# Layer norms and ball projection per group of four graphs, in a fully written-out slot schedule

**Profile.** One profiled execution on the slowest core, in us unless ns is written; L12 is line 12 of the kernel. 1 busy time (PEld: TensorE's weight loads), 2 busy tenths in 40 slices (PEclk: granted clock), 3 DMA queues, 4 the chain that ended last, 5 costly groups with the idle time before them and its releaser, 6 DMA issues.

```text
span 1105.2 us, 21371 instructions
## 1 busy us (share of the span) xinstructions
PE 976.6 (88%) x6252; PEld 609.8 (55%) x6252; DVE 859.1 (78%) x2390; ACT 879.2 (80%) x1969; POOL 746.4 (68%) x843
## 2 busy tenths in 40 slices
PE   3469979999999998999999998999999999999454
PEld 2334535565656575565556574565656575556353
DVE  4437587779898887889798887889898888875644
ACT  4488869988989897988899887988989897867342
POOL 3466757768687865878587875878687864855341
PEclk9569999999999999999999999999999999999768
DMA  4064228322734347332734347332735233432001
GB/s 117 10 145 94 49 49 200 81 46 41 175 72 107 58 98 134 96 68 49 174 68 106 59 99 134 87 77 45 175 68 112 52 85 80 105 68 68 19 29 39
DMA packets 238160, 95.03 MB, mean 86 GB/s; under 512 B 174416, under 2 KB 225744, under 8 KB 238032
## 3 DMA queue, kind: packets, MB, share of 16 engines
q1 hardware_dynamic: 236576, 92.77, 37.7%
q10 hardware_dynamic: 1456, 0.72, 0.2%
HBM read 17.90 MB, written 8.39 MB: 24 GB/s over the span
## 4 chain that ended last, share of the span: by engine, by line
PE 46%; POOL 22%; issue 14%; DVE 9%; ACT 7%; DMA 1%; SPq 1%; POOLq 1%; DVEq 0%; ACTq 0%
POOL d_s L481 6%; POOL hs_st L532 3%; PE p_agg L995 3%; PE p_r L978 3%; PE p_n L974 3%; PE p_n L975 3%; PE p_n L978 3%; PE p_z L978 3%; PE p_z L974 3%; PE p_z L975 3%; PE p_a L1034 3%; PE p_r L974 3%; PE p_r L975 3%; PE p_b L1052 3%; PE p_b L1053 3%
## 5 line engine op out<-in xcount | busy, mean ns | idle before, releaser
L532 POOL TENSOR_TENSOR hs_st<-h_st,hs_st 128x512 f16<-128x512 f32 x128 | 149.1, 1165 | 152.5 <-ACT hs_st L641 151.1
L481 POOL TENSOR_TENSOR d_s<-h_st,c_s 128x512 f32<-128x512 f32 x128 | 163.8, 1280 | 62.7 <-ACT c_s L648 62.2
L749 DVE SCALAR_TENSOR_TENSOR p_n<-p_n,bias_hn,r_s 128x512 f32<-128x512 f32 x160 | 120.8, 755 | 90.5 <-ACT r_s L580 78.8
L625 ACT ACTIVATE p_z<-p_z,bias_rz,down 128x512 f32<-128x512 f32 x160 | 119.5, 747 | 41.4 <-PE p_z L978 41.2
L580 ACT ACTIVATE r_s<-p_r,bias_rz,down 128x512 f32<-128x512 f32 x160 | 123.9, 774 | 22.9 <-PE p_r L978 22.8
L756 DVE TENSOR_TENSOR p_z<-p_z,d_s 128x512 f32<-128x512 f32 x160 | 111.1, 694 | 39.5 <-POOL d_s L481 39.2
L573 ACT ACTIVATE res<-res,ln 128x128 f32<-128x128 f32 x256 | 104.9, 485 | 25.9 <-POOL ln L527 16.6
L648 ACT ACTIVATE c_s<-p_n,bi,down 128x512 f32<-128x512 f32 x160 | 123.0, 769 | 1.8 <-PE p_n L978 1.7
L763 DVE TENSOR_TENSOR agg_lo<-p_agg,agg_hi 128x512 f16<-128x512 f32 x160 | 108.9, 681 | 9.0 <-ACT agg_hi L594 9.0
L760 DVE TENSOR_TENSOR h_st<-p_z,c_s 128x512 f32<-128x512 f32 x160 | 110.7, 692 | 5.5
L594 ACT ACTIVATE agg_hi<-p_agg 128x512 f16<-128x512 f32 x160 | 94.6, 591 | 16.6 <-PE p_agg L995 15.2
(11 more groups left out here) (207 smaller groups left out, 2863.9 us busy)
## 6 DMA issues: line engine op xcount, KB each, us to landing
x_in<-in_x_dram SPq DMA_DIRECT2D x32, 256.0 KB, 4.1
adj_in<-in_adj_dram SPq DMA_DIRECT2D x32, 256.0 KB, 3.9
adjT_mid<-adjT_pre SPq DMA_DIRECT2D x32, 256.0 KB, 3.3
x_post<-x_pre SPq DMA_DIRECT2D x32, 256.0 KB, 2.5
adjT_post<-adjT_mid SPq DMA_DIRECT2D x32, 256.0 KB, 3.5
out_dram<-v SPq DMA_DIRECT2D x32, 256.0 KB, 2.5
n_st<-hs_st SPq DMA_TRANSPOSE x128, 3.1
hs_first<-n_first SPq DMA_TRANSPOSE x32, 4.1
```

Of the source, the lines that this page charges most:

```text
L481: pool.tensor_tensor(d_s[:, u % 2], h_old[:, u % G], c_s[:, u % 2], ALU.subtract).then_inc(d_ready, 1)
L532: pool.tensor_tensor(hs_st[:, u % G, 1], h_st[:, u % G], hs_st[:, u % G, 0], ALU.subtract)\
L625: act.activation(p_zg[t % 2][:, :], p_zg[t % 2][:, :], ACT.Sigmoid, bias=bias_rz[:, 1:2], scale=down[:, 1:2]).then_inc(z_ready, 1)
L749: dve.scalar_tensor_tensor(out=p_n[t % 2][:, :], in0=p_n[t % 2][:, :], scalar=bias_hn[:, 0:1], in1=r_s[:, t % 2], op0=ALU.add, op1=ALU.mul ...
```

**Timings so far.**

| | before |
|---|---|
| median of 3 runs | 1108.66 us (1108.02 to 1111.62) |
| profiled execution | 1107.04 us, span 1105.2 us |
| TensorE matmul (PE) busy | 976.6 us, 88% |
| VectorE (DVE) busy | 859.1 us, 78% |
| ScalarE (ACT) busy | 879.2 us, 80% |
| GpSimd (POOL) busy | 746.4 us, 68% |
| chain that ended last | PE 46%, POOL 22%, issue 14%, DVE 9%, ACT 7% |

**Computes.**

```python
x = layernorm(x + project(expmap0(adj @ logmap0(x))))      # L0: norms, artanh, tanh, ball of radius 0.996
h = x                                                      # L1: gated graph network, five steps
for l in range(5):
    agg = (adj != 0).T @ (h @ weight[l])
    gi, gh = agg @ w_ih.T + b_ih, h @ w_hh.T + b_hh
    r, z = sigmoid(gi_r + gh_r), sigmoid(gi_z + gh_z)
    n = tanh(gi_n + r * gh_n)
    h = (1 - z) * n + z * h
x = layernorm(x + h * nodemask)
d = adj.sum(-1) - diag(adj)                                # L2: D^-1/2 adj D^-1/2
x = layernorm(x + dinv * (adj @ (dinv * (x @ W.T + b))))
g = layernorm(x) * gamma + beta                            # L3
x = layernorm(x + relu((adj @ g) @ W_rel + b_rel + g @ W_root))
```

**Modification.** The statistics of each layer norm are aggregated by one `bn_aggr` per graph, right for each group, where a series of small operations did it for a batch; the scales are then formed for the group on GpSimd. The ball projection's tanh, reciprocal and product are taken per group. All stages get new slots: the last stage of the work behind the recurrent steps, `POST_OUT`, moves from slot 25 to slot 10 of the pass after its batch. The order of the statements in a slot is new on every engine. The transposed adjacency is copied once (`adjT_pre` to `adjT_post`) and no longer by way of `adjT_mid`. The hardware loop is gone and every pass is written out. A part of the diff:

```diff
-PRE_IN = 3
-PRE_OFF = 0
-PRE_DEG = 1
+PRE_IN = 10
+PRE_OFF = 9
+PRE_DEG = 10
 PRE_SQ = 0
 PRE_NORM_MAX = 0
-PRE_NORM = 1
-PRE_ART_SERIES = 5
-PRE_ART_LN = 6
-PRE_ART_END = 6
-PRE_XT = 7
-PRE_MM = 8
-PRE_SUPSQ = 8
-PRE_BALL_MAX = 9
-PRE_BALL_NORM = 9
-PRE_BALL = 12
-PRE_BALL_END = 12
-PRE_V = 12
-PRE_V_BN = 12
-PRE_LN = 15
-PRE_LN_POW = 16
+PRE_NORM = 2
+PRE_ART_SERIES = 7
+PRE_ART_LN = 8
+PRE_ART_END = 9
+PRE_XT = 10
+PRE_MM = 11
...
+PRE_BALL_MAX = 13
+PRE_BALL_NORM = 13
+PRE_BALL = 13
+PRE_BALL_END = 14
+PRE_V = 14
+PRE_V_BN = 14
+PRE_LN = 14
+PRE_LN_POW = 15
 PRE_X1 = 16
-PRE_X1_HI = 16
-PRE_X1_LO = 18
-PRE_X1T = 19
-PRE_PAIR = 16
-DINV_MOVE = 0
-PRE_DINV = 12
-POST_V2 = -1
-POST_V2_BN = 0
-POST_LN2 = 4
-POST_LN2_POW = 4
-POST_X2 = 5
-POST_Z = 6
-POST_Y = 7
-POST_Y_BN = 7
-POST_LN3 = 11
-POST_LN3_POW = 12
-POST_X3 = 12
-POST_X3T = 13
-POST_REL = 14
-POST_CONV = 15
-POST_V4 = 15
-POST_V4_BN = 15
-POST_LN4 = 19
-POST_LN4_POW = 25
-POST_OUT = 25
+PRE_X1_HI = 17
+PRE_X1_LO = 17
+PRE_X1T = 17
+PRE_PAIR = 17
+DEG_MOVE = 8
+ADJ_MOVE = 8
+PRE_DINV = 13
+POST_V2 = -2
+POST_V2_BN = -2
...
+POST_LN2 = -1
+POST_LN2_POW = 0
+POST_X2 = 1
+POST_Z = 2
+POST_Y = 3
+POST_Y_BN = 3
+POST_LN3 = 3
+POST_LN3_POW = 4
...
+POST_CONV = 8
+POST_V4 = 8
+POST_V4_BN = 8
+POST_LN4 = 9
+POST_LN4_POW = 9
+POST_OUT = 10
...
-        def run(eng, slot, setup=None):
-
-
-
-
-            for b in range(-1, LOOP0):
+        def run(slot, setup=None):
+
+
+
+
+            for b in range(-1, NB + 2):
                 for t in range(S):
                     if setup and b == -1:
                         setup(t)
                     slot(b, t)
-            with eng.Fori(LOOP0, LOOP1) as b:
-                for t in range(S):
-                    slot(b, t)
-            for b in range(LOOP1, NB + 2):
-                for t in range(S):
-                    slot(b, t)
...
-        def ln_dve(dve, st, ln, step, steps, batch, st_done, used, eps=EPS):
-            me, mo, qe, qo = st[:, :, 1], st[:, :, 4], st[:, :, 2], st[:, :, 5]
-            ge(dve, used, G * batch)
-            ge(dve, st_done, G * batch + G)
...
-            if eps is None:
-                return
-            dve.tensor_scalar(ln[:, VAR_EPS], ln[:, 4], 1.0 / P, eps, ALU.mult, ALU.add).then_inc(step, 1)
...
+        def aggregate_stats(dve, st, mv, i, g, st_done, used, done):
+
+            free, there = (v if isinstance(v, int) else dve.compute_val(v) for v in (i + 1 - G, i + 1))
+            ge(dve, s_const, CONSTS)
+            ge(dve, used, free)
+            ge(dve, st_done, there)
+            for k in range(C * g, C * g + C):
+                last = dve.bn_aggr(mv[:, k], st[:, k])
+            last.then_inc(done, 1)
...
-                        sp.dma_start(adjT_mid[:, g], adjT_pre[:, g]).then_inc(adjT_mid_in[g], 16)
...
+                if ADJ_MOVE <= t < ADJ_MOVE + G and live(b):
+                    g = t - ADJ_MOVE
+                    read, there = counts(G * (b - 1) + g + 1, G * b + g + 1)
+                    ge(sp, conv_ps, read)
+                    ge(sp, adjT_ready, there)
+                    sp.dma_start(adjT_post[:, g], adjT_pre[:, g]).then_inc(adjT_post_in[g], 16)
...
+                for p, g in due(b, t, PRE_LN_POW, 1):
+                    part = slice(C * g, C * g + C)
+                    k0 = LN_PARTS * (G * p + g)
+                    ge(pool, mv1_ready, G * p + g + 1)
+                    pool.tensor_tensor(ln1[:, VAR_EPS, part], mv1[:, part, 1], consts16[:, EPS_C, part], ALU.add).then_inc(ln1_part, 1)
+                    pool.tensor_tensor(ln1[:, NEG_MEAN, part], mv1[:, part, 0], consts16[:, MINUS_C, part], ALU.mult).then_inc(ln1_part, 1)
+                    ge(pool, ln1_part, k0 + 1)
+                    pool.tensor_tensor(ln1[:, RSTD, part], ln1[:, VAR_EPS, part], half16[:, 1, part], ALU.pow)\
+                        .then_inc(ln1_part, 1)
+                    ge(pool, ln1_part, k0 + 3)
+                    pool.tensor_tensor(ln1[:, SHIFT, part], ln1[:, NEG_MEAN, part], ln1[:, RSTD, part], ALU.mult)\
+                        .then_inc(ln1_ready, 1)
+                for p, g in due(b, t, PRE_BALL_NORM, 1):
...
-                for p in due_batch(b, t, PRE_BALL, 1):
-                    ge(act, ball_norm, G * (p + 1))
-                    act.activation(ball[:, 2], ball[:, 1], ACT.Tanh).then_inc(ball_tanh, 1)
...
+                for p, g in due(b, t, PRE_BALL, 1):
+                    part = slice(C * g, C * g + C)
+                    ge(act, ball_norm, G * p + g + 1)
+                    act.activation(ball[:, 2, part], ball[:, 1, part], ACT.Tanh).then_inc(ball_tanh, 1)
...
+                for q, g in due(b, t, POST_LN4, -1):
+                    aggregate_stats(dve, st4, mv4, G * q + g, g, st4_done, out_ready, mv4_ready)
+                for p, g in due(b, t, PRE_BALL_END, 1):
+                    part = slice(C * g, C * g + C)
+                    k0 = BALL_STEPS * (G * p + g)
+
+                    ge(dve, ball_norm, G * p + g + 1)
+                    dve.reciprocal(ball[:, 3, part], ball[:, 1, part]).then_inc(ball_step, 1)
+                    ge(dve, ball_tanh, G * p + g + 1)
+                    ge(dve, ball_step, k0 + 1)
+
+                    dve.scalar_tensor_tensor(out=ball[:, 3, part], in0=ball[:, 2, part], scalar=BALL_MAX,
+                                             in1=ball[:, 3, part], op0=ALU.min, op1=ALU.mult).then_inc(ball_step, 1)
...
-                for p in due_batch(b, t, PRE_BALL_END, 1):
-                    k0 = BALL_STEPS * p
-
-                    ge(dve, ball_norm, G * (p + 1))
-                    dve.reciprocal(ball[:, 3], ball[:, 1]).then_inc(ball_step, 1)
-                    ge(dve, ball_tanh, p + 1)
-                    ge(dve, ball_step, k0 + 1)
-
-                    dve.scalar_tensor_tensor(out=ball[:, 3], in0=ball[:, 2], scalar=BALL_MAX, in1=ball[:, 3],
-                                             op0=ALU.min, op1=ALU.mult).then_inc(ball_step, 1)
...
-                for p in due_batch(b, t, PRE_LN, 1):
-                    ln_dve(dve, st1, ln1, ln1_step, LN_STEPS, p, st1_done, x1_ready)
...
+                for p, g in due(b, t, PRE_LN, 1):
+                    aggregate_stats(dve, st1, mv1, G * p + g, g, st1_done, x1_ready, mv1_ready)
...
+                for q, g in due(b, t, POST_LN3, -1):
+                    i, part = G * q + g, slice(C * g, C * g + C)
+                    aggregate_stats(dve, st3, mv3, i, g, st3_done, v4_done, mv3_ready)
+                    ge(dve, mv3_ready, i + 1)
+                    ge(dve, deg_moved, q + 1)
+                    dve.scalar_tensor_tensor(out=ln3[:, VAR_EPS, part], in0=degree_post[:, part], scalar=EPS,
+                                             in1=mv3[:, part, 1], op0=ALU.mult, op1=ALU.add).then_inc(ln3_step, 1)
+                    ge(dve, ln3_step, LN3_STEPS * i + 1)
+                    dve.scalar_tensor_tensor(out=ln3[:, LN3_SUM, part], in0=ln3[:, VAR_EPS, part], scalar=EPS,
+                                             in1=mv3[:, part, 1], op0=ALU.mult, op1=ALU.add).then_inc(ln3_step, 1)
...
```

More of the change, by code:

```diff
@@ L95 @@
 N_LEAD = 0
[L97 to L103, removed]
+SET_TURN = 5
+SET_ROWS = 6
+SET_SCALE = 4
+SET_SPLIT = 7
+SET_FOLD = 13
+SET_FOLDED = 16
+SET_END = 19
 ART_STEPS = 18
 BALL_STEPS = 2
-LN_STEPS = 7
-LN3_STEPS = 12
-LN2_PARTS = 3
+LN_PARTS = 3
+LN2_PARTS = 5
+LN3_STEPS = 2
+LN3_PARTS = 4
 def build(nc, x, adj, nodemask, weight, w_ih, w_hh, b_ih, b_hh, w2, b2, w_rel, b_rel, w_root, gamma, beta, out):
@@ L174, in build @@
         ball = sb("ball", [P, 4, BG])
[L175 removed]
+        deg_pre, deg_post = (sb(f"deg_{n}", [P, 2, BG]) for n in ("pre", "post"))
         degree, dinv_pre = deg_pre[:, 0], deg_pre[:, 1]
@@ L178, in build @@
         st1, st2, st3, st4 = (sb(f"st{i}", [P, BG, 6]) for i in range(1, 5))
-        ln1, ln4 = (sb(f"ln{i}", [P, 9, BG]) for i in (1, 4))
-        ln2 = sb("ln2", [P, 11, BG])
-        ln3 = sb("ln3", [P, 13, BG])
+        mv1, mv2, mv3, mv4 = (sb(f"mv{i}", [P, BG, 2]) for i in range(1, 5))
+        ln1, ln2, ln3, ln4 = (sb(f"ln{i}", [P, 8, BG]) for i in range(1, 5))
         linked = sb("linked", [P, G, W], F16)
@@ L348, in ln_pool @@
[L348 to L354, removed]
+        VAR_EPS, NEG_MEAN, RSTD, SHIFT = 0, 1, 2, 3
@@ L401, in slot @@
                                                hs_st[:, u % G].rearrange("p s w -> p (s w)")).then_inc(n_turned[u % G], 16)
[L402 to L413, removed]
+                if t == 5 and live(b):
+                    at, read = counts(b * BG, G * b)
+                    ge(sp, s_set_act, SET_MASK)
+                    ge(sp, v2_done, read)
+                    sp.dma_start(mask_post[:, :], maskT[:, bass.ds(at, BG)]).then_inc(mask_in, 16)
+                    for g in range(G):
+                        x1_there, = counts(G * b + g + 1)
+                        ge(sp, x1_ready, x1_there)
+                        sp.dma_start(x1_post[:, g], x1_pre[:, g]).then_inc(x1_post_in[g], 16)
```

(157 more changed lines are left out.)

338 lines of the change are left out of this document (119 added, 219 removed).

**Forecast.** TensorE was taken to bound the middle (busy 96.11 of 100 us), the chain from stage to stage the tail. The terms were 1108.7 - 13 - 25 - 5 + 4, about 1069, likeliest 1066 us, range 1040 to 1090.

**Outcome.** The edit saved 3.4% of the run time.

The kernel after takes 1072.97 us (median of 4 runs, 1072.47 to 1073.38) against 1110.14 us for the kernel before (4 runs, 1108.02 to 1111.62). The ratio is 0.9663, with a 95% interval of 0.9644 to 0.9682: 37.2 us less.

The account below looks back on a forecast made before the run.

Parts of the forecast that it names:

- The loop: Middle of the kernel: the hardware loop's three jumps back cost about 13 us, which writing out removes.
- The tail: Behind the last recurrent slot's reset gate: 14 fuller slots in place of 29, 52 us for 77.6, about 25 gained.
- The start: Up to the first reset gate: ball projection and first layer norm no longer wait for four groups, 5 us gained.
- The price in the middle: Eight batches: 64 aggregations per batch on VectorE and some GpSimd operations cost 0 to 1 us each, 4 in all.
- A little less idling of TensorE: Whole kernel: TensorE idles a little less, so the likeliest time is 1066 us and not the sum of about 1069.
- The way to the other side: Crowded slots make VectorE or GpSimd late for the recurrent chain: 6 us more per batch, 1113 us; slower had chance 0.07.

**Why the prediction was right, and where it was off.**

The measured 37.2 us have two main causes, the shorter tail and the hardware loop that went. The tail behind the last reset gate is 20.1 us shorter (77.6 to 57.5 us), and 57.6 us with the loop put back too. Writing out the loop alone, in the old kernel, took 15.5 us off (1110.4 to 1094.9 us), and all the rest of the change then took 21.9. Taken the other way round the shares differ: putting the loop back into the new kernel cost 31.9 us (1073.0 to 1104.9 us), so all the rest, with the loop kept, is worth only 5.5 us, because the looped middle is then 981.3 us long against 956.6 in the old kernel. So no single share belongs to the loop; it is 15.5 or 31.9 us by what stands around it. From the old kernel written out to the new one, the profiles show 6.4 us less in the start, 4.7 us more in the middle and 20.4 us less in the tail, 22.1 us, beside 21.9 us in the medians.

- **Forecast.** 1066 us with a range of 1040 to 1090, faster; 1073.0 us was measured. The direction and the range held; the likeliest value was 7 us too low. (The terms add up to 1069.7 us, which was given as about 1069.)
- **The loop, forecast at 13 us.** Right in mechanism and nearly in size. The four looped batches lost 13.2 us when written out, and the medians 15.5. In the trace of the old kernel TensorE stands for 3.3 us at the jump, and the granted clock behind it is 0.69 and 0.82, against 1.00 ahead of it. On what a jump does to the stream of instructions the Trainium skill, "Runtime: NRT & Kernel Launch", section "Instruction fetch mechanics", says "Branching breaks sequential prefetch" and that full unrolling is preferred for it. The trace agrees: the pause itself is only "issue" in it, but the queues that bring instructions move 6 packets in the 6 us around it, and 128 in the whole old kernel against 106 with the loop written out. What the forecast missed is that the loop's price hangs on the order of the work: 31.9 us in the new order, since the loop there also lengthens the slots ahead of the jump (5.4 and 7.3 us against 5.0 and 5.0) and the last looped batch, which has no jump behind it (127.8 us against 122.8). What in the loop does this stays open.
- **The tail, forecast at 25 us of gain.** It gave 20.1 us, from 77.6 to 57.5. The stated mechanism, a halt at each layer norm until all four groups are there, is right for most of it: with the halts of layer norms 2, 3 and 4 put back for the last batch alone, the new kernel took 1087.1 us, 14.1 more, and TensorE had waits of 6.4 and 6.0 us for ScalarE's normed rows again (7.4 and 7.2 in the old kernel, none over 3.1 after). The other 6 us are not shown to have a cause. The sizing was off: it counted slots, 29 at 2.4 us against 14 fuller ones, but both tails hold nearly the same work (204 and 200 matmuls). TensorE's own busy time in the tail is 35.4 us before and 34.3 after, at a granted clock of 0.67 to 0.90 after, and that hardly shrinks; its idle time fell from 42.2 to 23.2 us.
- **The start, forecast at 5 us.** The first reset gate moved from 71.0 to 65.5 us, 5.5 us.
- **The price in the middle, forecast at 4 us.** In sum it was 4.7 us against the old kernel written out. But it is made otherwise: six middle batches 1.9 us longer each, 11.4 in all, less 4.5 in the first batch and 2.4 in the last. And the reason given, the 64 aggregations per batch on VectorE, does not hold. VectorE is only 0.5 us a batch busier than before (106.2 against 105.7 us), and with a quarter of the aggregations the kernel took 1073.9 us, the same as with all within 0.1%. The 1.9 us are idle time of TensorE, nearly all behind VectorE (5.6 us in a middle batch against 3.9). That leaves the order of the work as their likely cause, which is argued: GpSimd's added work (98.0 us a batch against 93.3) was not tried alone, though no wait of TensorE in that batch ends with GpSimd. That the order matters is shown; which statement would give the time back is not, for the one tried, the reset gate's product moved to the head of the slot, made the kernel 41.6 us slower.
- **"A little less idling of TensorE", 3 us off the sum.** This failed: in the middle TensorE idles more. With the tail's 5 us, less the 2.5 us that the loop gave above its forecast, it makes most of the miss of 7 us; 1.4 us more are the old kernel itself, measured at 1110.1 us beside the new one where the forecast began at 1108.7.
- **The way to the other side.** Crowded slots that make VectorE late, 6 us per batch, 1113 us. The change stayed clear of it, but it is near: the aggregations done twice cost 4 us per batch (1106.2 us), the moved product 5.5 (1114.5 us).

**What to carry to other kernels.**

Read the price of a hardware loop at its jumps, as the pause of the busiest engine plus the lowered clock behind it, but take that for one schedule's price only: in another order of the same work it was 31.9 us in place of 15.5. In a pipeline's tail count the waits that end with the last group of a batch, not the slots. In a schedule as tight as this one, a change of busy time says little: leaving out three quarters of the aggregations, which made VectorE 11 us less busy, gave nothing, and moving one statement, with no work added, cost 42 us, so test each move by itself.

**What the runs showed of the hardware that I had not expected.**

Some operations of VectorE that begin while GpSimd works on a tile of 128x512 don't end until that does. The ball projection's product, 4 columns with two inputs in SBUF, took 1.23 us in place of 0.16 us in two kernels (the new one with the loop back, and with the aggregations doubled), each time ending within 0.03 us of GpSimd's difference, a 128x512 operation of 1.26 us. With the reset gate's product moved, it began 0.30 us after GpSimd's operation, took 0.99 us and ended with it again. The ball projection's multiply-add, four instructions in 1.13 us in the new kernel, took 3.06 us with the loop back and 2.14 us with the aggregations doubled while GpSimd's 128x512 operations ran. The comparison of the adjacency with zero, which has one input, took 1.26 us in place of 0.40 when it began 0.20 us into a 128x512 operation of GpSimd. The reset gate's product, whose first input is in PSUM, took at most 0.764 us in each of its 160 executions with the loop back and with the aggregations doubled, though 94 and 83 of them began inside such an operation. The old kernel has such meetings too: its multiply-adds, written out, are busy 7.4 us in one middle batch, those of the new kernel 4.5. The Trainium skill, "SBUF — State Buffer", section "SBUF: two separate sides", calls the pair of ports that the two engines share "an exclusive lock, not a bandwidth split", taken by VectorE for two SBUF inputs against a GpSimd operation that reads SBUF, and held for the whole instruction. For GpSimd's 128x512 operations the trace agrees with it in these numbers. For its operations on 4 columns it doesn't, and there the measurement decides: in the new kernel 74 instructions of the multiply-add ran wholly inside one of GpSimd's powers of 4 columns, which read SBUF and take 1.0 to 1.2 us by the profile, and none of them took over 0.352 us.

This is a likely reason why the schedule has a threshold, argued from the rows and not tried by itself. In the new kernel the product of 4 columns ends 0.38 us ahead of the start of GpSimd's difference (517.44 and 517.82 us), for the group shown, and no instruction of the multiply-add took over 0.394 us in the whole run. By these rows a delay of about half a microsecond ahead of it would turn 0.16 us into 1.23, and the next operations would meet GpSimd as well.
